# All three tiles picked ahead of attention, with the row groups and chunk steps spread over the other stages

**Trace summary.** One profiled execution on the slowest core, in us unless ns is written; L12 is line 12 of the kernel. 1 busy time (PEld: TensorE's weight loads), 2 busy tenths in 40 slices (PEclk: granted clock), 3 DMA queues, 4 the chain that ended last, 5 costly groups with the idle time before them and its releaser, 6 DMA issues.

```text
span 6948.3 us, 89815 instructions
## 1 busy us (share of the span) xinstructions
PE 6006.4 (86%) x25104; PEld 4197.0 (60%) x25104; DVE 3253.7 (47%) x14110; ACT 2046.1 (29%) x4406; POOL 4305.7 (62%) x4574
## 2 busy tenths in 40 slices
PE   3698998988898898989889898989989898997867
PEld 2566666665666666566656666665666666665533
DVE  6354452536445253645435364543526354451156
ACT  0132322423232332323233232323223232322322
POOL 2776757667575757757575775757576675757200
PEclk9875766768575666758576675857667685766667
DMA  1211111111111111111111111111111111111000
GB/s 38 78 53 45 54 40 55 44 50 53 42 53 40 55 40 54 53 42 52 40 55 39 55 52 43 53 39 56 40 55 48 46 53 41 54 40 54 16 19 13
DMA packets 165434, 321.89 MB, mean 46 GB/s; under 512 B 82141, under 2 KB 88885, under 8 KB 164719
## 3 DMA queue, kind: packets, MB, share of 16 engines
q0 software_dynamic: 144384, 295.20, 14.8%
q1 hardware_dynamic: 20158, 19.80, 1.0%
q10 hardware_dynamic: 304, 0.07, 0.0%
HBM read 310.17 MB, written 4.61 MB: 45 GB/s over the span
## 4 chain that ended last, share of the span: by engine, by line
PE 57%; DVE 24%; issue 8%; POOL 5%; ACT 4%; DMA 1%; DVEq 0%; ACTq 0%; POOLq 0%; SPq 0%
PE gath L601 8%; PE accu L470 6%; PE dense L460 6%; POOL store L420 5%; PE sims L640 5%; PE accu L646 5%; PE work L529 3%; PE work L633 3%; PE work L628 2%; DVE picks L1203 2%; DVE idxf L1207 2%; DVE picks L1212 2%; DVE ranks L1216 2%; PE dense L461 2%; PE dense L455 2%
## 5 line engine op out<-in xcount | busy, mean ns | idle before, releaser
L420 POOL DMA_INDIRECT store<-in,idx_now x4512 | 4289.1, 951 | 2048.8 <-issue 1360.2
L601 PEld LDWEIGHTS gath<-wbd,store 128*128 128x128 f32 (+1 forms) x9024 | 1658.0, 283 | 366.8 <-issue 248.7
L601 PE MATMUL gath<-wbd,store 128*128 128x8 f32 (+1 forms) x9024 | 1649.5, 322 | 173.4 <-DMA store<-in,idx_now 92.9
L470 PE MATMUL accu<-dense_w,store 128*128 128x375 f32 x2048 | 963.0, 557 | 1.9
L843 ACT ACTIVATE past<-dense,edge 128x375 bf16<-128x375 f32 x1024 | 589.4, 576 | 1039.3 <-PE dense L455 1035.2
L460 PE MATMUL dense<-parts_f,hot 128*128 128x375 bf16 x3072 | 782.5, 370 | 64.3 <-ACT dense_w L851 61.0
L460 PEld LDWEIGHTS dense<-parts_f,hot 128*128 128x128 bf16 x3072 | 287.8, 106 | 494.1 <-issue 415.5
L851 ACT ACTIVATE dense_w<-dense 128x375 f32<-128x375 f32 x1024 | 496.1, 484 | 286.7 <-PE dense L461 272.7
L470 PEld LDWEIGHTS accu<-dense_w,store 128*128 128x128 f32 x2048 | 428.1, 224 | 99.0 <-issue 51.4
L646 PEld LDWEIGHTS accu<-shared 125*125 125x125 f32 x1536 | 332.0, 328 | 152.9 <-issue 150.4
L455 PE MATMUL dense<-ranksT,hot 128*128 128x375 bf16 x1008 | 367.9, 365 | 58.3 <-ACT past L843 58.3
(11 more groups left out here) (268 smaller groups left out, 6631.8 us busy)
## 6 DMA issues: line engine op xcount, KB each, us to landing
store<-in,idx_now POOLq DMA_INDIRECT x4512, 2.5
x_in<-in SPq DMA_DIRECT2D x16, 187.5 KB
store<-in SPq DMA_DIRECT2D x1, 2048.0 KB, 8.5
queries_kept<-n3T SPq DMA_DIRECT2D x16, 93.8 KB
h_saved<-h SPq DMA_DIRECT2D x16, 93.8 KB
store<-queries_kept SPq DMA_DIRECT2D x16, 93.8 KB, 2.4
store<-h_saved SPq DMA_DIRECT2D x16, 93.8 KB
out<-store SPq DMA_DIRECT2D x16, 93.8 KB
```

The source lines that it names most:

```text
L420: nc.gpsimd.indirect_dma_start(rows[0:slots, r * PER + i, :], None, kv_table, bass.IndirectOffsetOnAxis(ap=idx_now[0:slots, at:at + 1], ax ...
L470: last = mm(accu[:, 0, 0:S], table[:, h, c, :], dense_w[:, (i - 1) % 2, :], start=(c == 0), stop=(c == CHUNKS - 1))
L601: last = mm(gath[:, 0, at:at + 8], rows[0:slots, r * PER + i, :], wbd[0:slots, t * GATHERS + n, :], start=True, stop=True)
```

**Starting point.**

| | before |
|---|---|
| time, median of 3 runs | 6934.5 us (6923.79 to 6937.29) |
| profiled execution: time, span | 6950.11 us, 6948.3 us |
| mean granted TensorE clock | 0.688 |
| TensorE (PE) busy | 6006.4 us, 86% |
| VectorE (DVE) busy | 3253.7 us, 47% |
| ScalarE (ACT) busy | 2046.1 us, 29% |
| GpSimd (POOL) busy | 4305.7 us, 62% |
| chain that ended last | PE 57%, DVE 24%, issue 8%, POOL 5%, ACT 4% |
| one turn of the loop, from the third tile's similarities at 2998.95 us to those at 3398.32 us | 399.4 us |

**Computes.**

```python
q = (x @ Wq).reshape(b, n, 8, 64) * 64 ** -0.5
qp = (x @ Wq_pk)...                                   # 2 parts, 8 heads, 32 wide
scores, idx = top_k(einsum('pbnhd,pkhd->pbnhk', qp, pk_keys), 16)   # 64 keys per part
score = scores[0][..., :, None] + scores[1][..., None, :]
final_scores, pk_idx = top_k(score.reshape(b, n, 8, 256), 16)
kv = softmax(final_scores)
k = einsum('bnhk,bnhkd->bnhd', kv, keys_table[ind])    # 4096 rows per head
v = einsum('bnhk,bnhkd->bnhd', kv, values_table[ind])
out = causal_softmax(q k^T) v @ Wo
```

**Change tried.** All three tiles of b+1 are picked ahead of attention of b. `take_first` is gone: all 36 row groups of a batch are fillers, with 5 beside each tile, 13 in the gradient stage and 8 in the preparation of the next turn. The chunk steps: 9 in the gradient stage, 10 in the preparation, 13 beside each tile, and 6 between the third tile and attention (`FILL_LATE`). The dense heads' inputs are cut into pieces (`turn_ranks`, `pair_scores` and their counterparts on ScalarE and VectorE) and stand inside the gradient stage. The third tile's weights are spread inside the gradient's normalisation. Nothing is added to or taken from what is computed.

```diff
-FILL_TURN = ((0, 1), (0, 1))
-FILL_GRADIENT = ((3, 1), (1, 1), (0, 1), (3, 1), (1, 0), (1, 0))
-FILL_PREPARE = ((1, 1), (1, 0), (1, 1), (1, 0), (2, 1), (1, 1), (1, 0), (1, 1), (2, 1))
-FILL_PICKS = (((19, 5), (4, 1)), ((18, 5), (4, 1)))
-FILL_LAST = (45, 12)
+FILL_TURN = ((0, 3), (0, 2))
+FILL_GRADIENT = ((0, 2), (3, 2), (2, 1), (2, 1), (2, 2))
+FILL_PREPARE = ((1, 1), (1, 1), (1, 1), (1, 1), (2, 1), (1, 0), (1, 1), (1, 1), (2, 1))
+FILL_PICKS = (((11, 4), (2, 1)),) * NT
+FILL_LATE = ((6, 0),)
+FILL_LAST = (45, 15)
...
         @block.tensor
-            def dense_inputs(b):
+            def turn_ranks(b):
                 for h in range(HD):
                     for t in range(NT):
                         last = tr(dense[:, h, tile(t)], ranks[:, t, h, :], ident[0:P, 0:P])
                 last.then_inc(s["rank_mm"], 1)
-                fill(b, *FILL_TURN[1])
+
+            def pair_scores(b):
+
                 pe.wait_ge(s["rank_done"], b + 1)
                 pe.wait_ge(s["zneg_done"], b + 1)
...
-            def take_first(b):
-                for g in range(GROUPS):
-                    take_group(b, 0, g)
-
             def fill(b, steps, groups):
                 for i in range(max(steps, groups)):
                     if i < groups:
-                        take_group(b, 1 + at_group[0] // GROUPS, at_group[0] % GROUPS)
-                        at_group[0] = (at_group[0] + 1) % (2 * GROUPS)
+                        take_group(b, at_group[0] // GROUPS, at_group[0] % GROUPS)
+                        at_group[0] = (at_group[0] + 1) % (NT * GROUPS)
                     if i < steps:
                         dense_steps(b, 1)
...
-            def gradient(b, turned_picks, fills=()):
-                fills = iter(fills)
+            def gradient(b, following):
+                fills = iter(FILL_GRADIENT if following else ())
...
-                between()
+                if following:
+                    turn_ranks(b + 1)
+                    fill(b + 1, *FILL_TURN[0])
                 pe.wait_ge(s["ml_n"], b + 1)
-                picks_taken(turned_picks)
                 turned(sims[:, 1], s["nTm_mm"])
-                between()
+                if following:
+                    pair_scores(b + 1)
+                    fill(b + 1, *FILL_TURN[1])
                 pe.wait_ge(s["nTm_done"], b + 1)
...
                 last.then_inc(s["g_mm"], 1)
+                between()
...
             with nc.tensor.Fori(0, B - 1) as b:
                 prepare(b + 1, FILL_PREPARE)
-                for t in range(2):
+                for t in range(NT):
                     similarities(b + 1, t)
                     for f in FILL_PICKS[t]:
                         fill(b, *f)
                     turn_picks(b + 1, t)
-                attention(b, b * NT + (NT + 2))
-                similarities(b + 1, 2)
-                take_first(b + 1)
-                fill(b + 1, *FILL_TURN[0])
-                turn_picks(b + 1, 2)
-                dense_inputs(b + 1)
-                gradient(b, b * NT + 2 * NT, FILL_GRADIENT)
+                fill(b, *FILL_LATE[0])
+                attention(b, b * NT + 2 * NT)
+                gradient(b, True)
...
         @block.scalar
             with nc.scalar.Fori(0, B - 1) as b:
                 prepare(b + 1, FILL_PREPARE)
-                for t in range(2):
+                for t in range(NT):
                     fill(b, *FILL_PICKS[t][0])
                     soften(b + 1, t)
                     fill(b, *FILL_PICKS[t][1])
                     turn_weights(b + 1, t)
+                log_sums(b + 1)
+                fill(b, *FILL_LATE[0])
                 attention(b)
-                keep(b + 1)
-                soften(b + 1, 2)
-                take_first(b + 1)
-                fill(b + 1, *FILL_TURN[0])
-                turn_weights(b + 1, 2)
-                dense_inputs(b + 1)
-                gradient(b, FILL_GRADIENT)
+                gradient(b, True)
...
         @block.vector
             def spread_weights(b, t):
                 dve.wait_ge(s["wT_done"], b * NT + t + 1)
+                if not (isinstance(b, int) and b == 0):
+                    dve.wait_ge(s["freed"], b * (NT * GROUPS) + ((t + 1 - NT) * GROUPS + RING))
...
-            def gradient(b):
-                normalise(h2, b + 1, s["ml_stats"], s["ml_var"], s["ml_std"], s["ml_inv"], s["ml_n"])
+            def gradient(b, following):
+                normalise(h2, b + 1, s["ml_stats"], s["ml_var"], s["ml_std"], s["ml_inv"], s["ml_n"],
+                          (lambda: spread_weights(b + 1, 2)) if following else None)
+                if following:
+                    low_part(b + 1)
...
             with nc.vector.Fori(0, B - 1) as b:
                 prepare(b + 1)
-                for t in range(2):
+                for t in range(NT):
                     pick_rows(b + 1, t)
+                    if t < 2:
+                        spread_weights(b + 1, t)
+                subtract_logs(b + 1)
                 attention(b)
-                for t in range(2):
-                    spread_weights(b + 1, t)
-                pick_rows(b + 1, 2)
-                spread_weights(b + 1, 2)
-                dense_inputs(b + 1)
-                gradient(b)
+                gradient(b, True)
```

More of the change, by code:

```diff
@@ L57 @@
 FAR = 1024.0
-FILL_TURN = ((0, 1), (0, 1))
-FILL_GRADIENT = ((3, 1), (1, 1), (0, 1), (3, 1), (1, 0), (1, 0))
-FILL_PREPARE = ((1, 1), (1, 0), (1, 1), (1, 0), (2, 1), (1, 1), (1, 0), (1, 1), (2, 1))
-FILL_PICKS = (((19, 5), (4, 1)), ((18, 5), (4, 1)))
-FILL_LAST = (45, 12)
-assert all(sum(f[k] for f in FILL_TURN + FILL_GRADIENT + FILL_PREPARE + FILL_PICKS[0] + FILL_PICKS[1]) == (STEPS + 1, 2 * GROUPS)[k] for k in range(2))
+FILL_TURN = ((0, 3), (0, 2))
[4 more added lines that the diff above has]
+FILL_LAST = (45, 15)
+FILLS = FILL_TURN + FILL_GRADIENT + FILL_PREPARE + sum(FILL_PICKS, ()) + FILL_LATE
+assert sum(f[0] for f in FILLS) == STEPS + 1 and sum(f[1] for f in FILLS) == NT * GROUPS
 HID, E = 256, 8
@@ L764, in _ @@
             prepare(0)
-            for t in range(2):
+            for t in range(NT):
                 similarities(0, t)
                 turn_picks(0, t)
-            similarities(0, 2)
-            take_first(0)
+            turn_ranks(0)
             fill(0, *FILL_TURN[0])
-            turn_picks(0, 2)
-            dense_inputs(0)
+            pair_scores(0)
+            fill(0, *FILL_TURN[1])
             for f in FILL_GRADIENT:
@@ L792, in _ @@
             attention(B - 1, B * NT)
-            gradient(B - 1, B * NT)
+            gradient(B - 1, False)
             nc.tensor.sem_inc(s["y_bias"], 1)
@@ L855, in dense_step, with log_sums, keep_ranks, high_part @@
                     nc.scalar.copy(kvT[:, HG + h, :], accu[:, 0, 0:S]).then_inc(s["acc_done"], 1)
-            def dense_inputs(b):
+            def log_sums(b):
+                act.wait_ge(s["wgt_done"], b * NT + NT)
+                fn(zlog[:], zsum[:], ACT.Ln).then_inc(s["zlog_done"], 1)
+            def keep_ranks(b):
                 act.wait_ge(s["rank_mm"], b + 1)
                 nc.scalar.copy(ranksT[:], dense[:, :, 0:S]).then_inc(s["rank_done"], 1)
-                fill(b, *FILL_TURN[1])
-                act.wait_ge(s["wgt_done"], b * NT + NT)
-                fn(zlog[:], zsum[:], ACT.Ln).then_inc(s["zlog_done"], 1)
+            def high_part(b):
                 act.wait_ge(s["pair_mm"], b + 1)
                 nc.scalar.copy(parts[:, 0], dense[:, :, 0:S]).then_inc(s["part_hi"], 1)
+            def middle_part(b):
                 act.wait_ge(s["part_rem"], b + 1)
@@ L923, in keep_half @@
                                gath[:, 0, 0:quads * 24].rearrange("p (g m c) -> p m c g", m=3, c=8)[:, :, HG:HG + 2]).then_inc(s["kv_done"], 1)
-            def take_first(b):
-                keep_half(b, 0, 0)
-                keep_half(b, 0, 1)
             at_group = [0]
@@ L936, in fill @@
                         if at_group[0] % HALF_GROUPS == 0:
-                            t, half = 1 + (at_group[0] - 1) // GROUPS, (at_group[0] - 1) % GROUPS // HALF_GROUPS
+                            t, half = (at_group[0] - 1) // GROUPS, (at_group[0] - 1) % GROUPS // HALF_GROUPS
                             keep_half(b, t, half)
-                        at_group[0] %= 2 * GROUPS
+                        at_group[0] %= NT * GROUPS
                     if i < steps:
@@ L967, in attention @@
                     nc.scalar.copy(pT[:, 1, :], dense[0:P, 0, 0:S]).then_inc(s["pT_done"], 1)
-            def gradient(b, fills=()):
-                fills = iter(fills)
+            def gradient(b, following):
+                fills = iter(FILL_GRADIENT if following else ())
                 def between():
                     fill(b + 1, *next(fills, (0, 0)))
+                if following:
+                    keep_ranks(b + 1)
+                    fill(b + 1, *FILL_TURN[0])
                 deviation(b + 1, s["ml_var"], s["ml_std"])
-                between()
```

(46 more changed lines are left out.)

**Predicted.** VectorE bounds tile picking, TensorE the gradient and attention stages. Per batch, 37 us made visible less 5, 8 and 5 us given back leaves 19; over 15 batches 285 us on 6934.5 gives 7220 us, range 6960 to 7390.

**After the run.** Run time went up by 7.4%.

The changed kernel takes 7445.1 us (median, 7407.1 to 7493.3) against 6930.3 us in the same comparison: 1.0742 times as long, 95% interval 1.0715 to 1.0769. That is slower, as forecast, but by 515 us and not 285.

What follows compares the result with a forecast made beforehand.

Steps and rivals of the forecast that it cites:

- VectorE sets the pace while a tile is picked: In tile picking VectorE limits, busy 49.28 of 56 us in the third tile; TensorE's work beside it is nearly free.
- What was given back: Savings per batch: 5 us in the first tile, 8 us in the gradient stage, 5 us in attention.
- The gradient stage's 8 us: Row groups fill part of the 13.6 us in which TensorE idles in the gradient stage, giving back 8 us.
- The warm start: At attention's start: the six steps may leave the clock high for the first few us, giving back 5 us.
- The first tile's 5 us: The first tile, 61 us with TensorE busy for 60.70, falls to the third's 56, giving back 5 us.
- What becomes visible: Nine row groups and six chunk steps moved to TensorE-bound stages cost 26 to 47 us per batch, by estimate 37.
- The other side: Six steps raise the clock and attention holds it: 28 us less per batch, about 6800 us; faster at 0.17.

**Why the prediction was right in direction and wrong in size.**

**The main cause.** TensorE's fillers (row groups and chunk steps) were moved from beside the VectorE-bound picks, where they cost little, to stages that TensorE bounds. With the order of the change kept and only the fillers moved back, the kernel took 6941.1 us, 0.9999 of the kernel before in the same comparison (0.9990 to 1.0009); so the added 515 us is the fillers' place, and picking the third tile ahead of attention is worth nothing by itself. Moved back, the fillers made the third tile 7.1 us longer and the rest of the turn 40.5 us shorter (means of the 14 whole turns of each trace). With only the ten row groups back it took 7098.0 us, 347 us less than the changed kernel; with only the six chunk steps back 7277.6 us, 168 us less.

**VectorE sets the pace while a tile is picked: right.** The three tiles take 174.4 us after and 178.5 before, with ten groups and six steps fewer beside them. What the fillers leave behind is idle time: TensorE waits 962.4 us in all for VectorE's weights at the tiles' ends, 226.1 us before, at a busy time of 6014 us against 6006.

**What was given back: right in sum, partly by luck.** The prediction took 18 us per turn: 5 from the first tile, 8 from idle time that groups fill in the gradient stage, 5 from a warm start of attention. Measured in one turn (from 2999 us before, from 3016 us after): 4.1 us in all the tiles, 2.2 us in attention, and 12.1 us of idle time filled, a stage's length less TensorE's busy time in it: 7.5 us in the gradient stage (61.78 - 48.03 before, 83.80 - 77.56 after) and 4.6 us in the preparation (75.11 - 68.15, 82.97 - 80.58). That is 18.4 us; the mean of 14 turns is 3.0 + 1.6 + 12.0 = 16.6 us. The gradient stage's 8 us was right. The warm start was put at more than twice its worth, and the preparation's idle time, which was not forecast, made up for it. The first tile's 5 us rested on 56 us for the third tile, from a window that ended early; it took 59.4 us.

**What becomes visible: this term was mis-sized.** The prediction gave 26 to 47 us per turn, and took 37, the middle between the prices at the two clocks. Measured: 55.1 us in this turn and 49.3 us in the mean of 14 turns, above even its upper end.

| moved work in a turn, us | predicted | measured, this turn | measured, mean of 14 turns |
|---|---|---|---|
| row groups in gradient and preparation | 9 at 2.63 = 24 | 10, 28.96 to 61.85 = 32.9 | 29.4 to 58.8 = 29.4 |
| six steps ahead of attention | 6 at 2.17 = 13 | 13.1 | 13.7 |
| other TensorE work of these two stages, which runs slower | nothing | 87.2 to 96.3 = 9.1 | 88.8 to 95.0 = 6.2 |
| sum | 37 | 55.1 | 49.3 |

55.1 - 18.4 = 36.7 us, the measured difference of this turn; 49.3 - 16.6 = 32.7 us, that of the mean turn, against the 19 us forecast.

So there were two faults in that step. A group was priced at the mean of the clocks, 2.63 us, while in bunches it ran at 3.42 us, the low level of 1.2 GHz: three in 10.25 us. One group was miscounted as well. And the moved groups were taken as a sum of their own durations, as if they left their neighbours alone. They did not. In the mean of 14 turns the granted clock of the gradient stage fell from 0.69 to 0.60 and of the preparation from 0.71 to 0.68, and the other work of the two stages took 6.2 us more. With only the ten row groups put back beside the tiles, the two stages took 61.5 and 74.2 us (81.9 and 80.5 with them), and that other work was at 90.3 us, between the 88.8 before and the 95.0 with the groups: 4.7 us are the groups' doing. The remaining 1.5 us came without them, and so did most of the gradient stage's lower clock (0.63 with the groups out); they go with the new order, and which part of it is open. The range had to reach the price at the low clock and beyond it, since no row said that the new place would be at the high one.

**The other side, that attention would hold the raised clock: refuted, as argued.** The six steps do raise it; they ran at 0.90. The first of attention's groups of 16 matmuls in the changed kernel starts warm, at 1.93 us, and the third is at the low level again, at 3.59 us (timeline: start us, us, operation):

```profile
3146.09 1.93 PE L628 MATMUL work<-wo_s,kvT 64*125 64x64 f32 x16 [1.13 <-ACT kvT L854]
3148.87 3.17 PE L628 MATMUL work<-wo_s,kvT 64*125 64x64 f32 x16 [0.85 <-ACT shared L946]
3152.90 3.59 PE L628 MATMUL work<-wo_s,kvT 64*125 64x64 f32 x16 [0.85 <-ACT shared L946]
```

The clock paid 2.2 us of attention's 84.0, for 13.1 us of steps. A warm start did not need them: with all fillers back beside the tiles and no steps ahead of attention, its first group took 1.93 us too, and attention 82.4 us. With only the six steps back, TensorE stood idle for 20.22 us at the third tile's end, and the first group took 3.59 us.

```profile
3327.84 1.93 PE L628 MATMUL work<-wo_s,kvT 64*125 64x64 f32 x16 [1.07 <-DVE idx_next L1243]
...
3502.82 3.59 PE L628 MATMUL work<-wo_s,kvT 64*125 64x64 f32 x16 [1.07 <-DVE idx_next L1243]
```

**What to carry to other kernels.**

Filler work is free only beside a stage that another engine ends, and only up to that stage's idle time; before moving it, write down for each stage which engine's wait ends it, and charge the full price where it is the filled engine. Price moved TensorE work at the clock of the place it goes to, not at a mean, and look for what it does to the clock of its neighbours. Read a stage over several turns: the preparation grew by 7.9 us in one turn and by 4.0 us in the mean. Fillers that use fetched data have a second limit: with the change's fillers in the old order, where the row groups are wanted sooner than they are fetched, the kernel took 8331 us, with 674.6 us of TensorE's waits on rows.

**What was not expected of the hardware.**

How often TensorE was busy at the low clock. In attention it is busy for 75.33 of 81.78 us at a granted clock of 0.52, which is the low level of 1.2 GHz nearly throughout; in the gradient stage of the changed kernel it is busy for 77.56 of 83.80 us, more than before (48.03 of 61.78), and the clock is lower, 0.59 against 0.69. Before it rose ahead of attention, the engine ran chunk steps (0.90 over the six of them). Before it fell, it ran attention's matmuls there and row groups elsewhere: at 5117.21 us of the changed kernel a row group took 2.15 us, and the same matmul of a chunk step took 0.32 us ahead of it and 0.52 us behind it. The Trainium skill, page "TensorE: Matmul & The Clock Gate", Part 1 on the clock gate, says that the throttled state is the default and that sustained activity releases it, and speaks of how busy the engine has been. The six steps agree with that, at 0.90; attention, at 0.52 and busy by the trace, does not. Whether the chip counts as busy what the trace does, no run here shows.
